# Graph layer with experts: a chunked opening, and weights stationary in the experts' first layer

## The edit

In the opening: a zero source of its own (26 rows of 80 values) fills the tables, so that of the edge-sum ring only the columns that no sum writes are cleared; each table has its own semaphore, and ScalarE's first copies wait for none of them. x is loaded and its statistics are taken in five chunks of five tiles, the later ones inside pass 1. ScalarE's queue carries only the biases, the first chunk of x and the projection weights; the other weights go on SyncE's queue behind rows and edges of chunk 3. Four groups of edge sums instead of ten come ahead of pass 1, so 62 instead of 56 fall into pass 2. The row of the graph bias and the scaling of the temperature move to between the passes.

In the experts: VectorE copies the first-layer weights of each step's expert (128x512) into a buffer of fixed place, two steps ahead; TensorE uses them as the stationary operand in 128x128 parts with the transposed rows moving, so the hidden rows come out transposed; the transpose and its copy are gone, and so is the bias matmul of that layer: Gelu adds the bias per partition, from a table (128x2x56) that VectorE makes after the routing, out of biases loaded column by column.

```diff
-    PRE = 10
+    PRE = 4
+    XC = 5
...
+        zero_rows = r1[:, 0:TROWS // 128 * TW]
+        x_dev = mq[0:P, :, :, :].rearrange("p g c e -> p (g c e)")[:, 0:XC * C].rearrange("p (t c) -> p t c", t=XC)
...
             load_rows(0)
             sp.wait_ge(edges_one, 1)
             load_edges(0)
-            sp.wait_ge(sums_zeroed, 1)
+            sp.wait_ge(zero_ready, 1)
             for k in range(G4):
-                sp.dma_start(tables[k].rearrange("(p r) f -> p (r f)", p=128),
-                             sums[:, 0:TROWS // 128, :].rearrange("p r f -> p (r f)")).then_inc(tables_zeroed, 16)
-            for a, z in PARTS:
-                sp.dma_start(x_res[a:z, :, :], x.rearrange("(p t) c -> p t c", p=P)[a:z]).then_inc(x_loaded, 16)
...
+                sp.dma_start(tables[k].rearrange("(p r) f -> p (r f)", p=128), zero_rows).then_inc(tables_zeroed[k], 16)
+            xv = x.rearrange("(p t) c -> p t c", p=P)
+
+            def load_x(c):
+                for a, z in PARTS:
+                    sp.dma_start(x_res[a:z, c * XC:(c + 1) * XC, :], xv[a:z, c * XC:(c + 1) * XC, :]).then_inc(x_loaded[c], 16)
+
+            def load_late(dst, s, slow=False):
+                sp.dma_start(dst, s, allow_slow_non_contiguous=slow).then_inc(w_loaded, 16)
+
+            load_rows(1)
+            load_edges(1)
+            sp.wait_ge(bias_ready, 1)
+            for m in range(3):
+                sp.dma_start(bias3[m:m + 1, :, :], bparts[:, m, :]).then_inc(bias_spread, 16)
+            load_x(1)
+            load_rows(2)
+            load_edges(2)
+            for c in range(2, T // XC):
+                load_x(c)
+            load_rows(3)
+            load_edges(3)
+            load_late(w1x[:, :, :], W1[0:C, :].rearrange("(k p) n -> p k n", p=128))
...
+            load_late(u0[:, :], u_in[0:1, :].rearrange("a p -> p a"), slow=True)
+            for k in range(KC):
+                load_late(b1_cols[:, k, :], eb1[:, k * 128:(k + 1) * 128].rearrange("e p -> p e"), slow=True)
+            load_late(temp[:, :], temperature.rearrange("(a n) -> a n", a=1).to_broadcast([P, H]))
+            load_late(wproj[:, :, :], WprojT.rearrange("(k p) n -> p k n", p=128))
+            load_late(w2s[:, :, :], W2.rearrange("(k p) n -> p k n", p=128))
+            load_late(wr[:, :, :], routerT.rearrange("(k p) n -> p k n", p=128))
+            for c in range(4, NCH):
                 load_rows(c)
                 load_edges(c)
...
-            pool.wait_ge(tables_zeroed, 16 * G4)
             for g in range(NGR):
                 if g % (CH // G4) == 0:
                     pool.wait_ge(addr_ready, g // (CH // G4) + 1)
                 pool.wait_ge(sums_ready, g + 1)
                 for k in range(G4):
                     j = g * G4 + k
+                    if g == 0:
+                        pool.wait_ge(tables_zeroed[k], 16)
                     wait(pool, added[k], 16 * g)
...
         def _(act):
-            def load(dst, s, slow=False):
-                act.dma_start(dst, s, allow_slow_non_contiguous=slow).then_inc(w_loaded, 16)
-
-            load(wqkv[:, :, :], WqkvT.rearrange("(k p) n -> p k n", p=128))
-            load(w1x[:, :, :], W1[0:C, :].rearrange("(k p) n -> p k n", p=128))
-            load(w1a[0:EA, :], W1[C:C + EA, :])
-            load(w1u[:, :], W1[C + EA:C + EA + 128, :])
-            load(bias_rows[0:3, :], bqkv.rearrange("(a n) -> a n", a=3))
+            def load(dst, s, done):
+                act.dma_start(dst, s).then_inc(done, 16)
+
+            load(bias_rows[0:3, :], bqkv.rearrange("(a n) -> a n", a=3), b_loaded)
+            load(bias_rows[3:4, :], bproj.rearrange("(a n) -> a n", a=1), b_loaded)
+            load(bias_rows[4:4 + E, :], eb1, b_loaded)
+            load(bias_rows[4 + E:4 + 2 * E, :], eb2, b_loaded)
             act.wait_ge(bias_zeroed, 1)
-            load(bias_more[3:4, :], b2.rearrange("(a n) -> a n", a=1))
-            load(w1a[EA:EA + 1, :], b1.rearrange("(a n) -> a n", a=1))
-            load(bias_rows[3:4, :], bproj.rearrange("(a n) -> a n", a=1))
-            load(u0[:, :], u_in[0:1, :].rearrange("a p -> p a"), slow=True)
-            load(temp[:, :], temperature.rearrange("(a n) -> a n", a=1).to_broadcast([P, H]))
-            load(wproj[:, :, :], WprojT.rearrange("(k p) n -> p k n", p=128))
-            load(w2s[:, :, :], W2.rearrange("(k p) n -> p k n", p=128))
-            load(wr[:, :, :], routerT.rearrange("(k p) n -> p k n", p=128))
-            load(bias_rows[4:4 + E, :], eb1)
-            load(bias_rows[4 + E:4 + 2 * E, :], eb2)
+            load(bias_more[3:4, :], b2.rearrange("(a n) -> a n", a=1), b_loaded)
+            xv = x.rearrange("(p t) c -> p t c", p=P)
+            for a, z in PARTS:
+                load(x_res[a:z, 0:XC, :], xv[a:z, 0:XC, :], x_loaded[0])
+            load(wqkv[:, :, :], WqkvT.rearrange("(k p) n -> p k n", p=128), wqkv_loaded)
...
-            act.wait_ge(tables_zeroed, 16 * G4)
-            for g in range(PRE):
+            def x_sums(c):
+
+                act.wait_ge(x_loaded[c], 32)
+                for t in range(c * XC, (c + 1) * XC):
+                    act.activation(x_dev[:, t % XC, :], x_res[:, t, :], ACT.Copy, accum_out=x_sum[:, t:t + 1]).then_inc(x_stats, 1)
+                act.wait_ge(x_stats, c * (2 * XC + 2) + XC)
+                here = slice(c * XC, (c + 1) * XC)
+                act.activation(neg_mean[:, here], x_sum[:, here], ACT.Copy, scale=-1.0 / C).then_inc(x_stats, 1)
+
+            def x_squares(c):
+
+                here = slice(c * XC, (c + 1) * XC)
+                act.wait_ge(x_stats, c * (2 * XC + 2) + XC + 1)
+                for t in range(c * XC, (c + 1) * XC):
+                    act.activation(x_dev[:, t % XC, :], x_res[:, t, :], ACT.Square, bias=neg_mean[:, t:t + 1],
+                                   accum_out=rstd[:, t:t + 1]).then_inc(x_stats, 1)
+                act.wait_ge(x_stats, c * (2 * XC + 2) + 2 * XC + 1)
+                act.activation(rstd[:, here], rstd[:, here], ACT.Copy, scale=1.0 / C, bias=LN_EPS).then_inc(x_stats, 1)
+                act.wait_ge(x_stats, (c + 1) * (2 * XC + 2))
+                act.activation(rstd[:, here], rstd[:, here], ACT.Sqrt).then_inc(std_ready, 1)
+
+            act.wait_ge(sums_zeroed, 1)
+            for g in range(2):
                 sums_copy(g)
-
-            act.wait_ge(x_loaded, 32)
...
-            act.wait_ge(bias_ready, 1)
-            for m in range(3):
-                act.dma_start(bias3[m:m + 1, :, :], bparts[:, m, :]).then_inc(bias_spread, 16)
+            x_sums(0)
+            x_squares(0)
+            for g in range(2, PRE):
+                sums_copy(g)
+            for k in range(G4):
+                act.wait_ge(tables_zeroed[k], 16)
...
+                    if t % XC == 0 and t + XC < T:
+                        x_sums(t // XC + 1)
+                    if t % XC == 1 and t + XC < T:
+                        x_squares(t // XC + 1)
...
                 s, h, nth = st
                 wait(act, eh_ps, s + 1)
-                wait(act, hg_ps, s - 1)
-                act.activation(hg[:, h % 2, :], bank(2 + h % 2, 128, 0, C), ACT.Gelu).then_inc(hg_ready, 1)
+                wait(act, ey_ps, s - 1)
+                for k in range(KC):
+                    z = act.activation(hT[:, h % 2, k * 128:(k + 1) * 128], bank(2 + h % 2, 128, k * 128, (k + 1) * 128), ACT.Gelu,
+                                       bias=step_bias[:, k, bass.ds(s, 1)])
+                z.then_inc(hT_ready, 1)
...
+            pe.wait_ge(consts, 20)
+            for b in (3, 4, 5, 6, 7):
+                mm(bank(b), lhsT=zeros[:, 0:128], rhs=zeros[:, 0:1].to_broadcast([128, BANK]), start=True, stop=False, skip_group_check=True)
             for g in range(PRE):
                 dedup(g)
-
-            pe.wait_ge(consts, 20)
-            pe.wait_ge(w_loaded, 16 * 15)
-            mm(ps[EA:EA + 1, 3 * BANK:3 * BANK + HID], lhsT=u0[:, :], rhs=w1u[:, :], start=True, stop=True).then_inc(brow_ps, 1)
-
-            pe.wait_ge(brow_read, 1)
+            pe.wait_ge(wqkv_loaded, 16)
             pe.wait_ge(bias_spread, 48)
-
-            for b in (3, 4, 5, 6, 7):
-                mm(bank(b), lhsT=zeros[:, 0:128], rhs=zeros[:, 0:1].to_broadcast([128, BANK]), start=True, stop=False, skip_group_check=True)
+            pe.wait_ge(ones_ready, 2)
...
+            pe.wait_ge(w_loaded, 16 * 11)
+            mm(ps[EA:EA + 1, 7 * BANK:7 * BANK + HID], lhsT=u0[:, :], rhs=w1u[:, :], start=True, stop=True).then_inc(brow_ps, 1)
...
@@ -1063,6 +1102,8 @@
                 if not inside(t):
                     return
                 wait(pe, attn_ready, t + 1)
+                if t == 0:
+                    pe.wait_ge(brow_read, 1)
                 wait(pe, x1_ready, t)
...
-            def hidden(st, col):
+            def hidden(st):
                 if not some(st):
                     return
                 s, h, nth = st
                 wait(pe, xsT_ready, s + 1)
```

(166 more changed lines are left out.)

7 lines of the change are left out of this document (removed).

## The computation

```python
xn = layernorm(x)
# graph branch: mean of the edge attributes by source node, then two layers
agg = segment_sum(edge_attr_64, src, 3125) / maximum(counts, 1)
g   = relu(concat([xn, agg, u[0]]) @ W1 + b1) @ W2 + b2
# attention branch: qn, kn normalized q, k of each head, v1 = [1, v]
kv_mod = einsum('hni,hnj,hne->hije', kn, kn, v1 / N)
kv     = einsum('hnd,hne->hde', kn, v1 / N)
y      = 0.5 * einsum('hni,hnj,hije->hne', qn, qn, kv_mod) + scale**2 * (qn @ kv) + scale**4 * sum(v1 / N)
m      = (y[..., 1:] / y[..., :1]) @ WprojT + bproj
x      = x + g + m
# experts
t      = layernorm(x)
w, e   = top_k(softmax(t @ router_w.T), 2), normalized over the two
out    = x + sum over the two experts e of w * (gelu(t @ w1[e] + b1[e]) @ w2[e] + b2[e])
```

## Baseline

| what | value |
| --- | --- |
| time, median of 3 runs | 1223.35 us (1216.89 to 1226.21) |
| the profiled execution | 1224.02 us, span 1222.2 us |
| PE busy | 943.8 us (77%) |
| DVE busy | 677.0 us (55%) |
| ACT busy | 357.3 us (29%) |
| POOL busy | 781.7 us (64%) |
| chain that ended last | PE 57%, POOL 17%, DMA 9%, issue 6%, DVE 5% |
| GpSimd's 416 indirect adds | 648.0 us busy, 159.9 us idle before them, 120.9 of it "issue" |
| moved by DMA, 0 to 30 us of the span | 337 GB/s, engines 99% busy |
| moved by DMA, 30 to 60 us | 218 GB/s, engines 101% busy |
| TensorE busy, 30 to 60 and 60 to 90 us | 11.17 and 2.62 us |
| TensorE busy, 1012 to 1190 us (experts) | 166.14 of 178 us |

### Its profile

One profiled execution on the slowest core, in us unless ns is written; L12 is line 12 of the kernel. 1 busy time (PEld: TensorE's weight loads), 2 busy tenths in 40 slices (PEclk: granted clock), 3 DMA queues, 4 the chain that ended last, 5 costly groups with the idle time before them and its releaser, 6 DMA issues.

```text
span 1222.2 us, 20643 instructions
## 1 busy us (share of the span) xinstructions
PE 943.8 (77%) x6706; PEld 678.6 (56%) x6707; DVE 677.0 (55%) x2018; ACT 357.3 (29%) x912; POOL 781.7 (64%) x575
## 2 busy tenths in 40 slices
PE   2308998798778999999999999925997008999960
PEld 2304544344336888888887888814886005666630
DVE  2306998677576666666566666305878402333324
ACT  0082232122113434434443444402434002222210
POOL 2588888888888888788888888860016771333320
PEclk9999999988898999999999999967979558999985
DMA  9944555545444565565555554467223232222239
GB/s 332 224 56 44 106 91 102 80 41 108 75 39 66 91 101 86 79 109 92 83 91 92 92 84 41 40 113 231 75 69 99 77 92 74 87 87 84 86 93 261
DMA packets 152487, 121.43 MB, mean 99 GB/s; under 512 B 123015, under 2 KB 142035, under 8 KB 148435
## 3 DMA queue, kind: packets, MB, share of 16 engines
q0 software_dynamic: 69376, 31.04, 24.8%
q1 hardware_dynamic: 76098, 75.82, 22.2%
q10 hardware_dynamic: 6926, 13.44, 3.5%
HBM read 75.23 MB, written 45.88 MB: 99 GB/s over the span
## 4 chain that ended last, share of the span: by engine, by line
PE 57%; POOL 17%; DMA 9%; issue 6%; DVE 5%; ACT 3%; SPq 1%; ACTq 0%; POOLq 0%; DVEq 0%
POOL edge_sums L636 14%; PE ps L1198 8%; PE ps L1043 7%; PE ps L1015 7%; PE ps L908 6%; PE ps L952 4%; PE ps L938 3%; PE ps L1024 3%; POOL routed_rows L659 3%; DMA edges<-in_edge_attr 3%; PE ps L1142 3%; DMA r2t<-expert_outputs 2%; PE ps L1199 2%; DMA edge_sums<-sums,addr 2%; PE ps L1047 2%
## 5 line engine op out<-in xcount | busy, mean ns | idle before, releaser
L636 POOL DMA_INDIRECT edge_sums<-sums,addr x416 | 648.0, 1558 | 159.9 <-issue 120.9
L908 PE MATMUL ps<-edges,same 128*128 128x65 f32 x832 | 121.2, 294 | 59.4 <-DMA edges<-in_edge_attr 36.2
L791 ACT ACTIVATE r<-ps 128x500 f32<-128x500 f32 (+1 forms) x225 | 126.2, 586 | 114.4 <-PE ps L1015 81.3
L908 PEld LDWEIGHTS ps<-edges,same 128*128 128x128 f32 x832 | 109.1, 206 | 79.9 <-DMA edges<-in_edge_attr 36.1
L1271 DVE SCALAR_TENSOR_TENSOR same<-srow,src_f,below 128x128 f32<-128x128 int32 x416 | 118.3, 346 | 39.2 <-DMA srow<-in_src_row 38.9
L667 POOL DMA_INDIRECT expert_outputs<-r x56 | 54.4, 972 | 120.9 <-DVE r L1648 118.3
L701 ACT ACTIVATE sums<-ps 128x260 f32<-128x260 f32 x104 | 40.7, 392 | 269.3 <-PE ps L908 172.0
L1198 PE MATMUL ps<-r2t,r 128*128 x448 | 117.6, 385 | 0.3 <-issue 0.3
L1381 DVE TENSOR_TENSOR r2t<-ps,r 125x2048 f32<-125x2048 f32 x50 | 113.1, 2262 | 0.0
L1015 PE MATMUL ps<-ident,r2t 125*128 125x125 f32 x800 | 105.8, 275 | 3.8 <-DVE r2t L1381 3.3
L1043 PE MATMUL ps<-r 128*64 128x125 f32 x1600 | 108.2, 277 | 0.0
(11 more groups left out here) (224 smaller groups left out, 1351.0 us busy)
## 6 DMA issues: line engine op xcount, KB each, us to landing
srow<-in_src_row SPq DMA_DIRECT2D x26, 1024.0 KB, 5.4
edges<-in_edge_attr SPq DMA_DIRECT2D x26, 512.0 KB
r<-routed_rows SPq DMA_DIRECT2D x56, 129.0 KB, 2.0
edge_sums<-sums,addr POOLq DMA_INDIRECT x416, 3.3
hpre_rows<-r ACTq DMA_DIRECT2D x25, 250.0 KB, 2.8
r<-hpre_rows SPq DMA_DIRECT2D x25, 250.0 KB, 2.7
edge_sums<-sums SPq DMA_DIRECT2D x4, 1040.0 KB, 14.6
r2t<-in_ew SPq DMA_DIRECT2D x4, 1024.0 KB, 14.6
```

The source lines that it names most:

```text
L636: pool.indirect_dma_start(out=tables[k], out_offset=bass.IndirectOffsetOnAxis(ap=addr[:, j:j + 1], axis=0), in_=sums[:, j % OR, :], in_off ...
L791: act.activation(phT[0:rows, j // 2 % 2 * 2 + j % 2, :], bank(1 + j % 2, rows, 0, QC * P), ACT.Copy).then_inc(grp_ready[j % 2], 1)
L908: m = mm(bank(b, 128, c0 + k * F, c0 + (k + 1) * F), lhsT=same[:, j % SR, :], rhs=edges[:, h, j % CH, :], start=True, stop=True)
```

## A guess before measuring

The prediction took GpSimd's chain of 416 indirect adds to bind up to the graph branch and TensorE the experts: 1223.35 - 12 (opening) - 24 (experts) = 1187 us, between 1170 and 1204.

## Timing with the edit

The edit saved 3.4% of the run time.

The changed kernel takes 1181.07 us in the median (1172.57 to 1181.64, 4 runs) beside 1224.12 us for the kernel before (1216.89 to 1226.21, 4 runs): a ratio of 0.966, 95% interval 0.962 to 0.970. The profiled execution has a span of 1179.5 us instead of 1222.2, so 42.7 us are to be found in the two traces.

The account below looks back on a forecast made before the run.

Parts of the forecast that it names:

- The adds bind, the passes do not: Up to the graph branch: GpSimd's 416 indirect adds, 1.85 us apart, bind; starting pass 1 some 50 us earlier gains little.
- The size of the opening: Opening: the first add starts at 18 to 24 us instead of 28.61, saving 12 us, between 4 and 22.
- The guess that early adds would lose some of the lead again: Opening: queues carry nearly the same bytes until about 50 us, so early adds still wait at times; no separate size.
- The experts' step: Experts, TensorE binds: one transpose pair dropped, first layer about 0.96 us, up to 1.1; saves 0.35 to 0.49 us a step.
- the forecast of 24 us: Experts' stage: the saving over 56 steps, 20 to 27 us, taken as 24.
- The counter-case: Experts: VectorE's read and copy bind steps at 3.2 us (+17 us), GpSimd starves some 10 us: 1250 us; slower: 0.04.
- The bias table: Before the experts: making it, some 3 us, hides behind the scatter of rows.

## Looking back

### Why the prediction was right in its direction and sum, and where its terms were off

**The main cause.** The forecast was 1187 us, 36 us less than before. The kernel got 43 us faster (1224.12 to 1181.07) by two causes that lie one behind the other. The experts' stage lost one pair of transposes and one bias matmul a step on TensorE, which was busy for all of the 140 us from 1030 to 1170 us there before: 2.89 us a step became 2.34, and the stage went from 171.6 to 145.5 us. And the chain of 416 indirect adds, which paces everything up to the graph branch, started at 17.4 instead of 28.6 us, so that its end came 13.9 us earlier; reading its tables back took another 4.9 us less. The new opening alone took 1205.9 us beside 1220.5, the new experts alone 1190.9 us beside the same.

**The adds bind, the passes do not: right.** The forecast said that starting pass 1 earlier is worth little by itself. In the changed kernel pass 1 starts at 30.6 us instead of 100.1, 70 us earlier, and its last 125x512 matmuls end at 294.7 us instead of 355.9, 61 us earlier; but the last add landed only 13.9 us earlier. With pass 1 held on TensorE until 64.8 us the kernel took 1176.7 us, no more than the 1181.1 of the full change; with the first add held until 49.95 us it took 1208.1 (one run). The busy shares do not show this: GpSimd was busy for 64% of the span and TensorE for 77%, and the chain that ended last ran mostly over TensorE (57%). What shows it is the spacing of the adds, 1.86 to 1.88 us each on average from 50 us to the end of the chain, in both kernels alike, with hardly a wait but "issue". TensorE kept up with the adds in pass 2 only just; given a lead it waits for them. Its busy share fell from 97% (560 to 800 us, before) to 85% (560 to 790 us, after), and the chain that ends last is now told over GpSimd (43%). The forecast counted 412 spacings of 1.85 us in the 767 us between 46.62 and 813.40 us; there are 410, 759 us of it, which changes nothing.

The 1.55 us of an add in a row are not the time until it has landed: the add issued at 798.36 us landed after 8.24 us. The Trainium skill says so on the page "Perfetto Trace Analysis", in its section on DMA instructions of the GPSIMD (SWDGE): the profiler's end is that of descriptor generation, not of the data movement. The trace agrees. With four tables in turn, an add has four times 1.85 us to land before the next one to its table.

**The size of the opening: the direction right, the term too small.** 12 us (4 to 22) were forecast; the run of the opening alone saved 14.6 us, the trace of the full change 18.7 us up to the first use of the tables. The forecast put the first add at 18 to 24 us, and it came at 17.4. Of the 11.2 us before, 6.56 us had been ScalarE waiting for the zeroed tables (its first copy started at 27.32 us and now at 16.16), and 3.6 us are TensorE's first sums, which started at 13.78 instead of 17.41 us because the edges were there 3.9 us sooner. The remaining 1.0 us is the sums themselves: the first 16 matmuls took 1.89 instead of 3.68 us, with TensorE busy clearing PSUM just ahead of them in the changed kernel and idle ahead of them before; the granted clock reads 1.00 in both stretches. The guess that early adds would lose some of the lead again was right, but they lost less than the 10.68 us wait of before had cost: the waits behind the first add fell from 19.2 to 16.0 us. And 4.9 us came at a place that the forecast did not look at: the last table was back 7.8 us after its read was issued, not 11.9. The five other runs with the new opening have 7.6 to 8.9 us there, the one with the old opening 11.4 us. What goes with it in all eight traces is how closely the last two reads follow each other: issued 0.8 us apart in the two kernels with the old opening (at 820.50 and 821.30 us before), 1.5 and 1.9 us apart in the two runs at 8.9 and 8.8 us, and 2.7 to 4.0 us apart where it took 7.6 to 7.9 us (at 803.90 and 806.61 us in the changed kernel). Before, the landing at 820.48 us that both reads waited for belonged to the add ahead of the last. That the two reads share the DMA engines is the likely reason; no run changed it by itself.

The DMA engines were 99% busy in the first 30 us before and after, with 337 and 312 GB/s. Moving the weights from ScalarE's queue to SyncE's changed the order of the bytes, not their number (16.66 and 16.46 MB in the first 60 us). The Trainium skill, "DMA: Bandwidth & Descriptors", section "Issuing engines are not separate DMA queues", has the same rule: DMAs of all engines end on the same 16 DMA engines, whichever engine starts them. The trace agrees, as far as the engines stayed full with either order. The edges were issued at 1.73 us in both kernels and came 3.9 us sooner in the changed one, where ScalarE's queue no longer carried the other weights beside them; the order was not tried by itself.

**The experts' step: the mechanism right, its size taken too carefully.** The forecast took TensorE's work as the step and 0.96 us for the new first layer, from matmuls of 125 columns in another stage, up to 1.1 us if weight loads slow it; so 0.35 to 0.49 us a step. The 0.96 us itself was rounded up: 1.84/16 is 0.115 us, and eight of these are 0.92 us. It measured 0.89 us, with no price for the eight weight loads, and the step fell by 0.55 us. The new form of the layer itself is worth nothing: the second layer, still in the old form, has four matmul rows of 256 columns in the trace, 0.22 us from one to the next, so about 0.87 us, and the first layer eight of 128 in 0.89 us. All of the 0.55 us is what fell away around it: 0.28 us of transposes and 0.28 us between 1.17 us for the layer with its bias matmul and 0.89 without.

For float32 the Trainium skill gives four passes ("FP8 and Floating Point Precision", section "TensorE Precision Notes") and, for a single matmul of N columns by itself, N/2.4 + 2.5 ns ("TensorE: Matmul & The Clock Gate", section "Back-to-back issue gap"). An estimate from these two is 4 matmuls x 4 x 55.8 ns = 0.89 us for the first layer and 2 x 4 x 109.2 ns = 0.87 us for the four rows of the second. The trace agrees with both, at a granted clock of 1.00 (the 2.4 GHz level) over these steps. For a stream with a weight load ahead of each matmul the same section gives 81 ns at 128 columns; by an estimate from that the first layer would take 16 x 81 ns = 1.30 us. The trace does not agree with this for float32: it has 0.89 us, and that decides.

**What the forecast of the stage left out.** 56 steps at 0.55 us would be 30.8 us; the stage gave 26.1. Every sixth step, where the loop turns, takes 3.0 to 3.1 us and did so before (3.1, but for the first turn): the eight turns gained next to nothing, some 4 us of the missing 4.7. A third buffer for the hidden rows left them at 2.9 to 3.1 us, and leaving out VectorE's copy left them at 3.0 to 3.1, the first one apart (2.7); their cause stays open. The loss at the turns and the too careful step largely cancel, and the forecast of 24 us came close partly by that luck.

**The counter-case did not occur.** VectorE's copy of 128x512 takes 0.43 us; without it and its register read the stage took 144.9 us instead of 145.5. Nor did GpSimd starve behind the queued loads: its waits behind the first add other than "issue" fell by 3.2 us. The bias table shows no cost either: from the first use of the tables to the first load of routed rows it took 180.8 us with it and 182.0 us with the new opening alone, which has no such table.

### What to carry to other kernels

Where a chain of equal steps on one engine runs at the same spacing from opening to end, only its first start and the waits inside it count: read the spacing over the whole span, whatever the shares of busy time and the chain by engine say. An engine that only just keeps up with the chain can stand in its place there, as TensorE did here. Before forecasting a new form of a matmul, count the matmul rows and columns in both forms; here four rows of 256 and eight of 128 took the same time, and what paid was what the form made superfluous, a transpose and a bias matmul. And in a rolled loop, forecast the turn apart from the step.

### What was not expected of the hardware

- What a row names as releaser need not be what holds the engine: at the loop's turn the row of TensorE named Gelu ([0.58 <-ACT r L908]), and with Gelu freed from the second layer the wait remained, put down to issue ([0.34 <-issue]).
- A VectorE copy of 128x512 float32 between SBUF tiles took 0.43 us, no more than a copy of 128x256 out of PSUM (0.43 us in the kernel before).
- Adds started in the busy opening wait for one another: 12.6 us of such waits when they start at 17.4 us, 2.8 us when they start at 49.95.
